# Pairwise bilinear products on one core: six output chunks in a ring of three instead of eight in a ring of four, and a semaphore for each step

## The diff under test

The 496 pairs of a tile are cut into six chunks of 76 to 90 pairs, in place of eight, and `out_chunk` has three slots in place of four. So a tile has six stores in place of eight. Each step t has its own pair of semaphores, `proj_ready[t]` and `unit_read[t]`, which count tiles; each group of transposed fields has its own pair too, and the transposes of W have another. The waits ask the same things as before with the new names. Two waits fall away where they are already implied: `project` waits for its group only at the first step that needs it. The instructions that compute and the bytes that move are the same.

```diff
-OUT_RING = 4
-CHUNKS = 8
+OUT_RING = 3
+CHUNKS = 6
...
-        bank_turned = sem("bank_turned")
-        bank_kept = sem("bank_kept")
-        proj_ready = sem("proj_ready")
-        product_ready = sem("product_ready")
-        relief_copied = sem("relief_copied")
+        w_bank_turned = sem("w_bank_turned")
+        w_bank_kept = sem("w_bank_kept")
+        group_turned = [sem(f"group_turned{g}") for g in range(NG)]
+        group_kept = [sem(f"group_kept{g}") for g in range(NG)]
+        proj_ready = [sem(f"proj_ready{t}") for t in range(NS)]
+        unit_read = [sem(f"unit_read{t}") for t in range(NS)]
...
# SyncE, before the store of a chunk
-                    on_dve, on_pool = products_before(r, b, ts[-1] + 1)
-                    sp.wait_ge(product_ready, on_dve)
+                    sp.wait_ge(unit_read[max(t for t in ts if not relieved(r, b, t))], s + 1)
                     if any(relieved(r, b, t) for t in ts):
-                        sp.wait_ge(relief_ready, on_pool)
+                        sp.wait_ge(relief_ready, relieved_before(r, b, ts[-1] + 1))
...
# TensorE, project
-                kept = group_event(r, b, needs_group[t]) + 1
+                if t == 0 or needs_group[t] > needs_group[t - 1]:
+                    pe.wait_ge(group_kept[needs_group[t]], s + 1)
                 if is_first(r, b):
-                    kept = max(kept, event_of[("w", (first_pair[t] + sizes[t] - 1) // W_PAIRS)] + 1)
-                pe.wait_ge(bank_kept, kept)
-                if t >= UNITS or not is_first(r, b):
-                    user = (r, b, t - UNITS) if t >= UNITS else (*before(r, b), t - UNITS + NS)
-                    on_dve, on_pool = products_before(*user)
-                    if relieved(*user):
-                        pe.wait_ge(relief_copied, on_pool + 1)
-                    else:
-                        pe.wait_ge(product_ready, on_dve + 1)
+                    pe.wait_ge(w_bank_kept, needs_w[t])
+                if t >= UNITS:
+                    pe.wait_ge(unit_read[t - UNITS], s + 1)
+                elif not is_first(r, b):
+                    pe.wait_ge(unit_read[t - UNITS + NS], s)
...
-                last.then_inc(proj_ready, 1)
+                last.then_inc(proj_ready[t], 1)
...
# ScalarE, relieve
-                act.wait_ge(proj_ready, (2 * r + b) * NS + t + 1)
+                act.wait_ge(proj_ready[t], 2 * r + b + 1)
...
-                               proj[:, t % UNITS, :, 0:n * HD]).then_inc(relief_copied, 1)
+                               proj[:, t % UNITS, :, 0:n * HD]).then_inc(unit_read[t], 1)
...
# GpSimd, multiply
-                pool.wait_ge(relief_copied, products_before(r, b, t)[1] + 1)
+                pool.wait_ge(unit_read[t], 2 * r + b + 1)
...
# VectorE
-                    dve.wait_ge(proj_ready, s * NS + t + 1)
+                    dve.wait_ge(proj_ready[t], s + 1)
...
-                    last.then_inc(product_ready, 1)
+                    last.then_inc(unit_read[t], 1)
```

More of the change, by code:

```diff
@@ L66, in bilinear_interaction @@
     relief = [t for t in range(NS) if t % RELIEF_EVERY == 0 and len(steps[t]) == 1]
-    ND, NR = NS - len(relief), len(relief)
+    NR = len(relief)
     NG = F // TURNED
@@ L166, in order, with relieved_before @@
                     if not (last and kind == "v" and n == NG)]
[L168 to L172, removed]
         def relieved(r, b, t):
             return t in relief and not is_first(r, b)
[L177 to L182, removed]
+        def relieved_before(r, b, t):
+            return (2 * r + b - 1) * NR + sum(n < t for n in relief)
         def wait_chunk_free(eng, r, b, c):
@@ L225, in turn_w @@
                 pe.wait_ge(w_loaded[k % W_STAGES], 16 * (k // W_STAGES + 1))
-                pe.wait_ge(bank_kept, event_of[("w", k)])
+                if k > 0:
+                    pe.wait_ge(w_bank_kept, k)
+                g = max(g for kind, g in first_events[:event_of[("w", k)]] if kind == "v")
+                pe.wait_ge(group_kept[g % NG], 1 + g // NG)
                 for m in range(W_ROWS // 2):
@@ L231, in turn_w @@
                                             w_stage[rows, k % W_STAGES, cols(2 * m, 2)], identity[rows, rows])
-                last.then_inc(bank_turned, 1)
+                last.then_inc(w_bank_turned, 1)
             def turn_group(r, b, g):
@@ L238, in turn_group @@
                     if g > 0:
-                        pe.wait_ge(bank_kept, group_event(r, b, g))
+                        pe.wait_ge(group_kept[g - 1], 1)
+                        pe.wait_ge(w_bank_kept, sum(kind == "w" for kind, _ in first_events[:event_of[("v", g)]]))
                 elif is_first(*before(r, b)) and g == 0:
-                    pe.wait_ge(bank_kept, group_event(r, b, g))
+                    pe.wait_ge(group_kept[NG - 1], 1)
+                    pe.wait_ge(w_bank_kept, NW)
                 for k in range(TURNED):
@@ L246, in turn_group @@
                                             v[b][batch, cols(g * TURNED + k, 2)], identity[batch, batch])
-                last.then_inc(bank_turned, 1)
+                last.then_inc(group_turned[g], 1)
             def project(r, b, t, last_tile):
                 s = 2 * r + b
-                kept = group_event(r, b, needs_group[t]) + 1
+                if t == 0 or needs_group[t] > needs_group[t - 1]:
+                    pe.wait_ge(group_kept[needs_group[t]], s + 1)
                 if is_first(r, b):
-                    kept = max(kept, event_of[("w", (first_pair[t] + sizes[t] - 1) // W_PAIRS)] + 1)
-                pe.wait_ge(bank_kept, kept)
-                if t >= UNITS or not is_first(r, b):
-                    user = (r, b, t - UNITS) if t >= UNITS else (*before(r, b), t - UNITS + NS)
-                    on_dve, on_pool = products_before(*user)
-                    if relieved(*user):
-                        pe.wait_ge(relief_copied, on_pool + 1)
-                    else:
-                        pe.wait_ge(product_ready, on_dve + 1)
+                    pe.wait_ge(w_bank_kept, needs_w[t])
[3 more added lines that the diff above has]
+                    pe.wait_ge(unit_read[t - UNITS + NS], s)
                 if turn_after.get(t) == NG and not last_tile:
@@ L297, in keep_w @@
             def keep_w(k):
-                act.wait_ge(bank_turned, event_of[("w", k)] + 1)
+                act.wait_ge(w_bank_turned, k + 1)
                 kept = w_turned[:, k * BANK:(k + 1) * BANK].rearrange("p (h x m) -> p h x m", h=2, m=W_ROWS // 2)
-                nc.scalar.copy(kept, turned[:, :, 0:BANK // 2].rearrange("p h (m x) -> p h x m", x=HALF)).then_inc(bank_kept, 1)
+                nc.scalar.copy(kept, turned[:, :, 0:BANK // 2].rearrange("p h (m x) -> p h x m", x=HALF)).then_inc(w_bank_kept, 1)
                 if k + W_STAGES < NW:
@@ L305, in keep_group @@
                 s = 2 * r + b
-                act.wait_ge(bank_turned, group_event(r, b, g) + 1)
+                act.wait_ge(group_turned[g], s + 1)
                 if not is_first(r, b):
-                    act.wait_ge(proj_ready, (s - 1) * NS + done_with[g])
+                    act.wait_ge(proj_ready[done_with[g] - 1], s)
                 nc.scalar.copy(s_turned[:, g].rearrange("p k (h x) -> p h k x", h=2),
-                               turned[:].rearrange("p h (k x) -> p h k x", x=HALF)).then_inc(bank_kept, 1)
+                               turned[:].rearrange("p h (k x) -> p h k x", x=HALF)).then_inc(group_kept[g], 1)
             def relieve(r, b, t):
                 wait_chunk_free(act, r, b, chunk_of[t])
-                act.wait_ge(proj_ready, (2 * r + b) * NS + t + 1)
+                act.wait_ge(proj_ready[t], 2 * r + b + 1)
                 (_, _, n, _), = steps[t]
                 nc.scalar.copy(by_parity(out_chunk[:, chunk_of[t] % OUT_RING, in_chunk(t):in_chunk(t) + n * D]),
-                               proj[:, t % UNITS, :, 0:n * HD]).then_inc(relief_copied, 1)
+                               proj[:, t % UNITS, :, 0:n * HD]).then_inc(unit_read[t], 1)
             def super_tile(r, b, last=False):
```

## The program it belongs to

```python
def _L0_rec_ref(feature_emb, W):          # feature_emb (2048, 32, 64), W (496, 64, 64)
    idx_i = jnp.asarray(PAIRS[:, 0])      # PAIRS = list(combinations(range(32), 2))
    idx_j = jnp.asarray(PAIRS[:, 1])
    v_i = feature_emb[:, idx_i, :]
    v_j = feature_emb[:, idx_j, :]
    proj = jnp.einsum('bpd,ped->bpe', v_i, W)
    return proj * v_j                     # (2048, 496, 64)
```

## The kernel as it stood

| | before |
|---|---|
| median of 3 runs | 700.74 us |
| lowest, highest | 698.56, 700.86 us |
| the profiled execution's own time | 701.89 us |
| its span in the profile | 698.6 us |
| granted TensorE clock, mean | 0.953 |
| PE busy | 558.7 us (80%) |
| DVE busy | 471.0 us (67%) |
| GpSimd busy | 283.1 us (41%) |
| ScalarE busy | 214.0 us (31%) |
| moved by DMA | 285.25 MB, of it 260.05 MB written |
| mean rate over the span | 408 GB/s |

### Profiler output for the unedited kernel

The page is one execution under the profiler, slowest core; times in us unless marked ns, Lnnn a source line. Parts: engine busy times, 40 slices in busy tenths (PEclk is TensorE's granted clock), DMA queues, the critical chain, the costliest instruction groups (busy, mean ns, idle before and its releaser), DMA issues.

```text
span 698.6 us, 11478 instructions
## 1 busy us (share of the span) xinstructions
PE 558.7 (80%) x4216; PEld 310.6 (44%) x4216; DVE 471.0 (67%) x586; ACT 214.0 (31%) x246; POOL 283.1 (41%) x158
## 2 busy tenths in 40 slices
PE   5989896977869888796977969788696887869781
PEld 3445453534436344453534536344453534536351
DVE  2869775866757767575766857667485866757771
ACT  3443232322323323232322323223232322323220
POOL 0002544443443544444443444544344443444550
PEclk9999999999999999999998999999899999999995
DMA  9999999999999999999999999999999999999995
GB/s 321 414 417 382 406 428 432 433 420 429 423 418 412 387 430 413 431 425 394 429 395 432 388 413 426 414 427 388 427 410 384 431 427 428 392 417 426 413 420 230
DMA packets 25365, 285.25 MB, mean 408 GB/s; under 512 B 2816, under 2 KB 2816, under 8 KB 7040
## 3 DMA queue, kind: packets, MB, share of 16 engines
q1 hardware_dynamic: 23760, 282.08, 97.2%
q10 hardware_dynamic: 1584, 2.88, 1.1%
HBM read 24.90 MB, written 260.05 MB: 408 GB/s over the span
## 4 chain that ended last, share of the span: by engine, by line
issue 46%; POOL 36%; PE 8%; DMA 5%; ACT 1%; POOLq 1%; DVE 1%; SPq 0%; DVEq 0%; ACTq 0%
POOL out_chunk L350 36%; PE proj L270 6%; DMA out_dram<-out_chunk 4%; PE turned L230 2%; DMA w_stage<-w_dram 1%; ACT w_turned L300 1%; DVE out_chunk L380 1%; POOLq L347 1%; PE turned L245 1%; ACT s_turned L309 0%; ACT out_chunk L317 0%; SPq L213 0%; POOLq L359 0%; DVEq L121 0%; SPq L194 0%
## 5 line engine op out<-in xcount | busy, mean ns | idle before, releaser
L270 PE MATMUL proj<-w_turned,s_turned 64*128 64x320 f32 (+15 forms) x2944 | 528.6, 493 | 113.9 <-DVE out_chunk L380 78.1
L380 DVE TENSOR_TENSOR out_chunk<-proj,v 128x832 f32<-128x832 f32 (+11 forms) x586 | 471.0, 845 | 213.9 <-DMA out_dram<-out_chunk 118.4
L350 POOL TENSOR_TENSOR out_chunk<-out_chunk,v 128x640 f32<-128x640 f32 (+7 forms) x150 | 282.2, 1882 | 397.3 <-ACT out_chunk L317 397.3
L270 PEld LDWEIGHTS proj<-w_turned,s_turned 64*128 64x128 f32 x2944 | 264.6, 197 | 320.1 <-DVE out_chunk L380 144.2
L317 ACT COPY out_chunk<-proj 128x640 f32<-128x640 f32 (+7 forms) x150 | 135.8, 905 | 375.3 <-DMA out_dram<-out_chunk 201.4
L309 ACT COPY s_turned<-turned 128x1024 f32<-128x1024 f32 x64 | 65.1, 1018 | 66.7 <-PE turned L245 66.7
L245 PEld LDWEIGHTS turned<-identity,v 64*128 64x128 f32 x1024 | 43.4, 140 | 29.8 <-issue 24.8
L245 PE MATMUL turned<-identity,v 64*128 64x64 f32 x1024 | 43.3, 224 | 5.5 <-DMA v<-emb_dram 5.4
L300 ACT COPY w_turned<-turned 128x512 f32<-128x512 f32 x31 | 18.2, 587 | 22.8 <-PE turned L230 22.8
L230 PEld LDWEIGHTS turned<-identity,w_stage 64*128 64x128 f32 x248 | 12.0, 147 | 23.2 <-issue 21.9
L230 PE MATMUL turned<-identity,w_stage 64*128 64x64 f32 x248 | 15.0, 242 | 5.8 <-ACT s_turned L309 2.2
## 6 DMA issues: line engine op xcount, KB each, us to landing
out_dram<-out_chunk SPq DMA_DIRECT2D x32, 2112.0 KB, 15.2
out_dram<-out_chunk SPq DMA_DIRECT2D x16, 2240.0 KB, 14.7
out_dram<-out_chunk SPq DMA_DIRECT2D x16, 2016.0 KB, 14.4
out_dram<-out_chunk SPq DMA_DIRECT2D x16, 1952.0 KB, 18.0
out_dram<-out_chunk SPq DMA_DIRECT2D x16, 1888.0 KB, 16.8
out_dram<-out_chunk SPq DMA_DIRECT2D x16, 1824.0 KB, 17.5
out_dram<-out_chunk SPq DMA_DIRECT2D x16, 1728.0 KB, 14.7
v<-emb_dram SPq DMA_DIRECT2D x15, 1024.0 KB, 17.2
```

The source lines that it names most:

```text
L270: last = pe.matmul(proj[:, t % UNITS, half, at * HD:(at + n) * HD], s_turned[rows, window // TURNED, window % TURNED, :], w_turned[rows, p ...
L350: nc.gpsimd.tensor_tensor(chunk, chunk, v[b][:, padded(j, n)], ALU.mult).then_inc(relief_ready, 1)
L380: last = nc.vector.tensor_tensor(by_parity(out_chunk[:, c % OUT_RING, to:to + n * D]), proj[:, t % UNITS, :, at * HD:(at + n) * HD], by_pa ...
```

## On the chip

Change in run time: +0.42%.

The kernel became slightly slower. Its median is 703.18 us over 20 runs, beside 699.66 us for the kernel before over 20 runs; the ratio is 1.0042, 95% interval 1.0027 to 1.0057. The profiled execution of the kernel after took 704.64 us, its span is 702.6 us. The change lies within 0.5%, and it lies on the slow side of no change. One of the 20 runs took 730.74 us at a granted clock of 0.659, and the ratio leaves it out. The six chunks hold 72 to 95 pairs (store packets of 18,432 to 24,320 bytes), not 76 to 90 as the description of the change says; so a slot has room for 95 pairs.

The account below looks back on a forecast made before the run. The prediction took the kernel to be bound by its stores and summed -2.6 (packets) + 1.5 (start) + 0.3 (end) to about -1 us. It expected 699.8 us, range 695 to 706 us, with 0.5 for within 0.5%.

Parts of the forecast that it names:

- The kernel is bound by its stores: Main queue: keeps the 16 DMA engines busy for 97.2% of the span; VectorE and ScalarE wait 118.4 and 201.4 us.
- The new semaphores lie off the path: Semaphores and TensorE: the new semaphores, and whatever they free on TensorE, do not move the end; no gain counted.
- The bytes stay the same, so only the number of packets counts: 2.6 us saved: Output stores: 4,608 packets fewer at some 9 ns each over 16 engines save 2.6 us, 1.4 to 3.8.
- A slower start, 1.5 us: First tiles: larger chunks are handed over later; some 0.65 MB stay unissued, 1.5 us at 430 GB/s.
- A longer end, 0.3 us: Last stores: a larger last chunk may add up to half a microsecond; 0.3 us in the sum.
- Rival: three slots leave too little queued, the queue runs dry: Output ring: dry 1 us per tile from the second, 15 us added, about 715 us; slower by over 0.5% given 0.25.

## Looking back

### Why the prediction was wrong

About 1 us less was forecast, and the kernel takes 3.5 us more. The main cause is the slot that was taken away: with three slots in place of four, each load of the next tile's fields costs more time, and this is more than the fewer and larger stores save. The step of the prediction that failed is that with the bytes unchanged only the number of packets counts. Without the reloading of fields the kernel after took 660.6 us and the kernel before 664.6; with it they took 703.2 and 700.3 (the kernel before in the runs of the experiments). So the same 14 loads cost 42.6 us in place of 35.7, 6.9 us more, against a gain of 4.1 in all the rest. The mean 8,192-byte packet of a field load went from 386 to 424 ns.

How that is shown: with the six chunks in a ring of three put alone into the kernel before, it took 1.0054 of its time, so the semaphores are not the cause. Without the reloads the kernel after is the faster one, so the change costs time only where there are field loads. With six chunks in a ring of four the kernel took 703.7 us, and in a ring of three 710.6, both with fewer places for W to wait in (8 for 20), which slows their start. With the first tile left out, eight chunks in four slots took 624.3 us, six in four 620.9, and six in three 628.3 with 8 places and 630.8 with 20, all with own semaphores: the larger stores save some 3 us, and the lost slot costs 7 to 10. So it is the slot and not the size of the stores. Nor is it TensorE, although its granted clock was lower after the change (0.912 for 0.953): the DMA engines did not wait more, and without the reloads the kernel after was faster at a clock of 0.968 than the kernel before at 0.986.

How a slot does it is less sure. The last of the 16 DMA engines lands its part of a store 7.0 us after the middle one in the kernel before and 3.5 us in the kernel after; with six chunks it is 9.1 us in four slots and 3.4 in three. So with fewer slots the engines run less far apart and reach a load more nearly together. The 8 KB field packets that had at least 15 such packets, themselves counted, in flight at their middle were 325 of 1,920 in the kernel before and 799 in the kernel after, and with six chunks 149 in four slots and 813 in three. In the kernel after those took 462 ns in the mean, and those with fewer than eight took 369. That the number of loads at once makes each slow rests on that correlation alone. A slow packet is also longer in flight, which makes part of the correlation by itself, and company alone is not enough: in the kernel before without reloads the 19 packets with 15 or more in flight took 309 ns, the median. Loads were not spaced out by hand.

Point by point:

- **The kernel is bound by its stores.** Right. The main queue kept the 16 DMA engines busy for 97.4% of the span, and VectorE and ScalarE still wait 112.1 and 143.6 us for slots.
- **The new semaphores lie off the path.** Wrong by a small amount. Alone they make the kernel 0.43% faster (697.6 us beside 700.3), most of it in idle time of the DMA engines (8.4 us for 10.9). That is as much as the whole gain forecast for the packets. Beside six chunks in a ring of three no gain is clear (1.0042 with them, 1.0054 without, and the intervals overlap). What makes it is open.
- **The bytes stay the same, so only the number of packets counts: 2.6 us saved.** This is the step that failed. The price of a packet was of the right size: the stores at their median packet times came to 1.2 us less of the mean DMA engine, and their semaphore packets to 0.3 less, 1.5 us together, inside the 1.4 to 3.8 given for it. The 2.6 us by which all store packets fell where the fields are not reloaded (611.1 us for 613.7) meet the forecast by luck in part, since 2.1 of them are time over the median. What failed is the "only": 6.9 us more for the loads was put at nothing. The estimate was a fit of one cost per packet and one per byte to the busy shares of two queues, and it treated a byte as costing the same whatever else is in flight. The busy shares of the queues are sums over loads and stores and could not show otherwise, but the packets of the kernel before did: its field packets had a median of 309 ns and a mean of 386.
- **A slower start, 1.5 us.** Mis-sized. It took a chunk's whole growth, 0.65 MB, as not yet issued. In its first 80 us the kernel before moved 30.7 MB (20 us each at 329, 422, 403 and 383 GB/s), the kernel after 30.5 MB (at 301, 421, 420 and 384), 0.2 MB less, which at 430 GB/s is 0.5 us. It is lost in the first 20 us and partly made up from 40 to 60 us.
- **A longer end, 0.3 us.** Not borne out. The engines that were done early had been idle at the end of the kernel before; in the last 25 us the mean engine stood idle for 7.7 us before and for 5.2 us after.
- **Rival: three slots leave too little queued, the queue runs dry.** The count of slots was the right suspect, by another way. The queue does not run dry, which was to add 15 us: idle time of the mean engine fell from 10.9 to 9.3 us in all. The loss is in how long packets take.

The sum as measured, in microseconds of the mean DMA engine: field loads +5.1, stores' time over their median +2.3, stores at their median -1.2, W loads and semaphore packets -0.6, idle -1.6, together +4.0, which is the difference of the two spans. The medians of the runs differ by 3.5 us. The 2.3 us are in the store that is issued right ahead of a load.

### What to carry to other kernels

In a kernel bound by DMA, a ring's depth does more than keep the queue from running dry: here it was also the room in which the DMA engines drifted apart, 7.0 to 9.1 us with four slots and 3.4 to 3.6 with three. Where a rare burst of reads runs among steady writes, check the mean against the median of its packets, and the rate in the stretch of the burst, before a slot is traded for larger stores. A rate in the middle of such a kernel can be borrowed from its end, where the engines ahead wait for the last one; compare the time of whole tiles by their last landing. Put a change of buffers and a change of semaphores to the test one by one; here their effects, +0.54% and -0.43%, partly hid each other.

### What the runs showed of the hardware

- **A packet's own cost in a store is small.** In the kernels before and after the median store packet took 516 ns at 13,824 bytes, 667 at 17,920 and 902 at 24,320: 37.7 ns per 1,024 bytes and about 8 ns more each. That slope is 27.2 bytes per ns, 435 GB/s over 16 engines. The Trainium skill, DMA: Bandwidth & Descriptors, "Where 436 GB/s comes from", gives 435.2 GB/s as the ceiling of the 16 ports; the trace agrees.
- **One part of a store lands well behind the others.** Over the stores between 300 and 600 us the last engine landed on the average 5.0 us after the second to last in the kernel before and 3.1 us in the kernel after. At the end of the kernel before, 14 engines finish the last store within 0.2 us of each other, one 0.8 us after them, and the last one 6.0 us after that. The slots bound how far the others run ahead of it: 7.0 us with eight chunks in four slots, 9.1 us with six in four and 3.4 to 3.6 us with six in three. The records do not number the engines, so whether it is the same one each time, and why it is behind, no run here shows.
- **Loads in company are slower in the mean.** The mean 8 KB load took 343 ns with fewer than eight in flight and 463 ns with 15 or more in the kernel before; which of the two makes the other is not shown. The Trainium skill, DMA: Bandwidth & Descriptors, "Latency and other measured facts", reports lower rates for copies whose rows lie at large powers of two in HBM, and infers that streams in lock-step meet in the same channels. Its clearly slow cases begin at a distance of 2 MiB, and the rows of the fields lie 8 KB apart, so for this kernel it is a hint only; no run here changes that distance.
